# Graph attention layer: the weighted sum reads back the rows that the scores gathered, and GpSimd weighs them

**Profile.** The page is one execution under the profiler, slowest core; times in us unless marked ns, Lnnn a source line. Parts: engine busy times, 40 slices in busy tenths (PEclk is TensorE's granted clock), DMA queues, the critical chain, the costliest instruction groups (busy, mean ns, idle before and its releaser), DMA issues.

```text
span 4231.4 us, 105655 instructions
## 1 busy us (share of the span) xinstructions
PE 3480.5 (82%) x22515; PEld 2732.9 (65%) x22515; DVE 3142.4 (74%) x10271; ACT 1824.5 (43%) x4365; POOL 2933.9 (69%) x3022
## 2 busy tenths in 40 slices
PE   6899994888888888887888878888788888788885
PEld 4789883555556666665666656666566666566664
DVE  3666667777777777776888867788778788688886
ACT  3344443555552344443444434444434444344444
POOL 1777773777773777775777757777667777577774
PEclk8999997999998999998999989999999999899997
DMA  5677772666662555553555535555455555355553
GB/s 157 204 207 208 208 201 80 188 197 195 197 178 71 150 157 155 156 156 120 157 157 157 157 119 156 157 159 156 124 153 157 158 157 157 120 156 157 157 156 99
DMA packets 386781, 667.52 MB, mean 158 GB/s; under 512 B 73038, under 2 KB 212508, under 8 KB 386601
## 3 DMA queue, kind: packets, MB, share of 16 engines
q0 software_dynamic: 140960, 385.28, 32.5%
q1 hardware_dynamic: 229961, 253.59, 19.6%
q10 hardware_dynamic: 15808, 28.06, 1.7%
HBM read 609.56 MB, written 57.08 MB: 158 GB/s over the span
## 4 chain that ended last, share of the span: by engine, by line
POOL 29%; issue 19%; DMA 9%; PE 4%; DVE 3%; ACT 1%; DVEq 1%; POOLq 1%; ACTq 0%
POOL xg L1093 29%; DMA xg<-gcn_table,idx 9%; PE ps L1110 3%; PE ps L1127 1%; DVE acc L1278 1%; DVE idx L223 1%; DVE ring_a L1234 1%; PE ps L1118 0%; ACT xg L1177 0%; POOLq L1089 0%; DVE acc L1252 0%; ACT ring_b L1162 0%; DVE ring_c L1296 0%; ACT fifths L1039 0%; PE ps L1136 0%
## 5 line engine op out<-in xcount | busy, mean ns | idle before, releaser
L1093 POOL DMA_INDIRECT xg<-gcn_table,idx x2080 | 1976.3, 950 | 716.7 <-issue 669.2
L1162 ACT ACTIVATE ring_b<-ring_a,dinv_src 128x256 f32<-128x256 f32 x2080 | 1056.2, 508 | 1624.9 <-DVE ring_a L1234 1624.8
L1127 PEld LDWEIGHTS ps<-S,ring_b 128*128 128x128 f32 x8320 | 1138.3, 191 | 919.0 <-ACT ring_b L1162 621.5
L1127 PE MATMUL ps<-S,ring_b 128*128 128x128 f32 x8320 | 1399.6, 291 | 397.2 <-ACT ring_b L1162 301.0
L1118 PE MATMUL ps<-conv,attr_in 128*128 128x256 f32 x4160 | 1247.8, 382 | 2.6 <-DVE bwd_max L1216 2.6
L1234 DVE TENSOR_TENSOR ring_a<-ps,xg 128x256 f32<-128x256 f32 x2080 | 878.1, 422 | 359.5 <-DMA xg<-gcn_table,idx 332.2
L1252 DVE TENSOR_TENSOR acc<-acc,ps 128x256 f32 x2080 | 865.0, 416 | 167.3 <-PE ps L1127 157.5
L1230 DVE TENSOR_SCALAR S<-iota_f,dst_rel 128x128 f32<-128x128 f32 x2080 | 644.2, 310 | 7.3 <-issue 0.6
L1118 PEld LDWEIGHTS ps<-conv,attr_in 128*128 128x128 f32 x4160 | 635.1, 193 | 5.4 <-DVE bwd_max L1216 4.6
L213 POOL DMA_INDIRECT xg<-xl_table,idx x416 | 436.3, 1049 | 170.7 <-issue 111.3
L213 POOL DMA_INDIRECT xg<-x_l_rows,idx x416 | 400.1, 962 | 166.6 <-issue 113.2
(11 more groups left out here) (198 smaller groups left out, 3280.2 us busy)
## 6 DMA issues: line engine op xcount, KB each, us to landing
attr_in<-attr_T SPq DMA_DIRECT2D x520, 256.0 KB, 3.0
acc<-xr_table SPq DMA_DIRECT2D x416, 128.0 KB
xg<-gcn_table,idx POOLq DMA_INDIRECT x2080, 3.2
attr_T<-attr_out ACTq DMA_DIRECT2D x104, 256.0 KB
attr_in<-in_edge_attr SPq DMA_DIRECT2D x78, 256.0 KB
gcn_table<-bwd_max SPq DMA_DIRECT2D x125, 128.0 KB
xg<-x_l_rows,idx POOLq DMA_INDIRECT x416
xg<-xl_table,idx POOLq DMA_INDIRECT x416
```

Source lines behind the costliest of these rows:

```text
L1093: pool.indirect_dma_start(xg[:, c, 0:D], None, gcn_table, bass.IndirectOffsetOnAxis(ap=idx[:, c:c + 1], axis=0)).then_inc(cxg_in[c], 16)
L1127: last = nc.tensor.matmul(o[:, a * P:a * P + P], ring_b[:, c % RING, a * P:a * P + P], S[:, c % RING, :], start=True, stop=True)
L1162: nc.scalar.activation(ring_b[:, c % RING, :], ring_a[:, c % RING, :], ACT.Relu, scale=dinv_src[:, ds(k * NC + c, 1)]).then_inc(c_msg, 1)
```

**Old kernel.**

| | us |
|---|---|
| median of 3 runs (4234.64 to 4241.16) | 4236.55 |
| the profiled execution | 4233.19 |
| its span, first to last instruction | 4231.4 |
| block of the scores, about 110 to 647 | 537 |
| block of the weighted sum, about 699 to 1271 | 572 |
| a convolution layer, first of five, about 1345 to 1922 | 577 |

**Computes.**

```
x_l = (x @ W_l + b_l).reshape(n, 8, 32)
x_r = (x @ W_r + b_r).reshape(n, 8, 32)
x_j = x_l[src]                                   # one row of 256 per edge
g = leaky_relu(x_r[dst] + x_j, 0.2)
alpha = einsum('ehc,hc->eh', g, att) + log(edge_weight)[:, None]
ex = exp(alpha - segment_max(alpha, dst)[dst])
alpha = ex / (segment_sum(ex, dst)[dst] + 1e-16)
out = segment_sum(x_j * alpha[..., None], dst) + bias
```

```
msg = dinv[row] * dinv[col] * relu(xl[row] + edge_attr @ We[l] + be[l])    # row = src, col = dst
agg = zeros.at[col].add(msg)
```

**Modification.** The second gather goes away. In the scores block ScalarE issues, after each group of four tiles, a DMA that writes the group's 512 KB of gathered rows as they lie in `xg` to a new table in DRAM, `x_l_stash`. VectorE refills a group's indices one group later than before, and only once the group's write has landed (`stash_out`). In the weighted-sum block SyncE's queue reads a group back with one 512 KB DMA when TensorE is done with the group's last use, and GpSimd multiplies the rows by the weights in place, in `xg`. TensorE takes its weights straight from `xg`; `ring_a` is not used there any more. Of every four one-hots VectorE makes the first in one step, and ScalarE the other three. `xl_table` is dropped, so dinv moves to a table of its own for the first convolution layer, `gcn0_table` with rows of 257 words: that layer's gathers fetch dinv, and its VectorE waits for all four gathers of a group before the first tile of the group.

The core of the diff:

```diff
-        xl_table = nc.dram_tensor("xl_table", (NP, GW), F32).ap()
+        x_l_stash = nc.dram_tensor("x_l_stash", (NT // G, P, G * D), F32).ap()
+        gcn0_table = nc.dram_tensor("gcn0_table", (TT * P, GW), F32).ap()
...
-                    sp.dma_start(xl_table[rows, 0:D], stage[:, q, 0:D]).then_inc(gt_out[q], 16)
...
-                pipelined(act, [(5, onehot_T), (2, fifth)])
+                def keep_rows(k, c):
+                    if c % G == G - 1:
+                        g = c // G
+                        act.wait_ge(axg_in[g], 16 * G * (k + 1))
+                        act.dma_start(x_l_stash[ds(k * NG + g, 1), :, :].rearrange("k p e -> (k p) e"),
+                                      xgd[:, g * G:g * G + G, :].rearrange("p c d -> p (c d)")
+                                      ).then_inc(stash_out[g], 16)
+
+                pipelined(act, [(5, onehot_T), (2, fifth), (2, keep_rows)])
...
                 def refill(k, c):
                     if c % G == G - 1:
-                        next_indices(k, c // G, aidx_ready)
+                        g = (c // G - 1) % NG
+                        dve.wait_ge(stash_out[g], 16 * (k + (1 if g == NG - 1 else 2)))
+                        nc.vector.tensor_copy(idx[:, g * G:g * G + G],
+                                              src_idx[:, ds((k if g == NG - 1 else k + 1) * NC + g * G, G)]
+                                              ).then_inc(aidx_ready, 1)
...
-                gathers(pool, xl_table, GW, bidx_ready, bxg_in, 0)
+                def weigh(k, c):
+                    g = c // G
+                    if c % G == 0:
+                        wait_apart(pool, bxg_in[g], 16 * (k + 1))
+                        wait_apart(pool, bex_ready, k * NG + g + 1)
+                    rows = xgd[:, c, :].rearrange("p (h d) -> p h d", h=H)
+                    nc.gpsimd.tensor_tensor(rows, rows, ex_g[:, g, :, c % G].unsqueeze(2).to_broadcast([P, H, C]),
+                                            ALU.mult).then_inc(b_ready, 1)
+
+                pipelined(pool, [(0, weigh)])
...
                     for g in range(NG):
+                        sp.wait_ge(b_mm, G * (k * NG + g) + G)
+                        sp.dma_start(xgd[:, g * G:g * G + G, :].rearrange("p c d -> p (c d)"),
+                                     x_l_stash[ds(k * NG + g, 1), :, :].rearrange("k p e -> (k p) e")
+                                     ).then_inc(bxg_in[g], 16)
                         sp.wait_ge(bat_T, reuse(k * NG + g))
...
-                pipelined(dve, [(2, weigh), (0, load_bases), (0, add)])
+                pipelined(dve, [(8, weights), (3, onehot), (0, load_bases), (0, add)])
...
-                            pool.indirect_dma_start(xg[:, c, 0:D], None, gcn_table,
+                            pool.indirect_dma_start(xgd[:, c, :] if l else xg[:, c, :], None,
+                                                    gcn_table if l else gcn0_table,
...
+                        if l == 0 and c % G == 0:
+                            for i in range(G):
+                                dve.wait_ge(cxg_in[c + i], 16 * (l * KT + k + 1))
+                            nc.vector.tensor_copy(dinv_src[:, ds(k * NC + c, G)].unsqueeze(2), xg[:, c:c + G, D:GW])
```

More of the change, by code:

```diff
@@ L203, in bases, with gathers @@
                                                             skip_runtime_bounds_check_because="clamped to N - 1")[1]
-        def gathers(pool, table, width, idx_ready, arrived, layer):
+        def gathers(pool, table, idx_ready, arrived):
             with pool.Fori(0, KT) as k:
@@ L210, in gathers, with first_indices @@
                         if c == g * G:
-                            wait_apart(pool, idx_ready, (layer * (KT + 1) + k) * NG + g + 1)
-                        pool.indirect_dma_start(xg[:, c, 0:width], None, table,
+                            wait_apart(pool, idx_ready, k * NG + g + 1)
+                        pool.indirect_dma_start(xgd[:, c, :], None, table,
                                                 bass.IndirectOffsetOnAxis(ap=idx[:, c:c + 1], axis=0)
                                                 ).then_inc(arrived[g], 16)
-        def first_indices(idx_ready):
-            for g in range(NG):
+        def first_indices(idx_ready, groups=NG):
+            for g in range(groups):
                 nc.vector.tensor_copy(idx[:, g * G:g * G + G], src_idx[:, g * G:g * G + G]).then_inc(idx_ready, 1)
@@ L234, in program @@
         gx_T, gx_copy, gt_mm, gt_row = [ring_sem(n, 2) for n in ("gx_T", "gx_copy", "gt_mm", "gt_row")]
-        gt_out = [ring_sem(f"gt_out{q}", 48) for q in range(2)]
+        gt_out = [ring_sem(f"gt_out{q}", 32) for q in range(2)]
         aidx_ready, axg_in = sem("aidx_ready"), [sem(f"axg_in{g}") for g in range(NG)]
@@ L241, in program @@
         gx_done = ring_sem("gx_done", NC)
+        stash_out = [ring_sem(f"stash_out{g}", 16) for g in range(NG)]
         asc_copied = ring_sem("asc_copied", 2)
@@ L248, in program @@
         deg_done, root_done, dinv_done, dinv_out = [sem(n) for n in ("deg_done", "root_done", "dinv_done", "dinv_out")]
-        bidx_ready, bxg_in = sem("bidx_ready"), [sem(f"bxg_in{g}") for g in range(NG)]
+        bxg_in = [sem(f"bxg_in{g}") for g in range(NG)]
         bat_in = [sem(f"bat_in{g}") for g in range(NG)]
-        b_square, b_S, b_ready, b_mm, b_acc = [ring_sem(n) for n in ("b_square", "b_S", "b_ready", "b_mm", "b_acc")]
+        b_square, b_S_dve, b_ready = sem("b_square"), sem("b_S_dve"), sem("b_ready")
+        b_S_act, b_mm, b_acc = ring_sem("b_S_act", G - 1), ring_sem("b_mm", NC), ring_sem("b_acc")
         bex_ready = sem("bex_ready")
@@ L530, in _ @@
             def _(pool):
-                gathers(pool, x_l_rows, D, aidx_ready, axg_in, 0)
+                gathers(pool, x_l_rows, aidx_ready, axg_in)
             @block.sync
@@ L596, in fifth @@
                     nc.scalar.mul(fifths[:, c % RING, :], ps[2 + c % RING][:, 0:D], 0.2).then_inc(afifth, 1)
-                pipelined(act, [(5, onehot_T), (2, fifth)])
+                def keep_rows(k, c):
[6 more added lines that the diff above has]
+                pipelined(act, [(5, onehot_T), (2, fifth), (2, keep_rows)])
+                for g in range(NG):
+                    act.wait_ge(stash_out[g], 16 * (KT + 1))
             @block.vector
@@ L798, in product @@
                     n = k * NC + c
-                    pe.wait_ge(b_S, of(n))
-                    pe.wait_ge(b_ready, of(n))
+                    if c % G == 0:
+                        pe.wait_ge(b_S_dve, k * NG + c // G + 1)
+                    else:
+                        pe.wait_ge(b_S_act, act_tiles(k, c) + G - 1)
+                    pe.wait_ge(b_ready, n + 1)
                     pe.wait_ge(b_acc, reuse(n))
```

68 lines of the change are left out of this document (34 added, 34 removed).

**Predicted.** The prediction took GpSimd's gather issue to bound the scores, weighted sum and layers, with TensorE next in the weighted sum. Terms −6 − 115 + 22 + 2 + 3 = −94 gave 4139, adjusted to the runs' median 4143 us; range 4105 to 4220.

**Outcome.** New time over old: 0.9834, so faster.

Four runs of the changed kernel took 4159.19 to 4174.88 us, median 4169.06; four of the kernel before, 4234.64 to 4241.16, median 4238.49. The ratio is 0.9834, with a 95% interval of 0.9812 to 0.9857: faster by 1.7%, about 70 us. The forecast was 4143 us, so 26 us of the expected gain are missing. The runs of the changed kernel lie 15.7 us apart, those of the kernel before 6.5 us.

The account below looks back on a forecast made before the run.

Parts of the forecast that it names:

- tables: Table stores: one of three stores for each 128 nodes goes, −6 us.
- scores: Scores block: the added writes nearly fill the DMA engines, 1.32 us a tile against 1.267, +22 us.
- end of the scores, softmax: End of the scores block: it ends only when the last write has landed, +2 us.
- weighted sum: Weighted-sum block: rows come by plain DMA, TensorE sets the pace at 1.06 us a tile, −115 us.
- first layer: First layer: VectorE takes tiles in groups, three more tiles are left after the last landing, +3 us.
- The 11 us for stalls: Weighted sum: an estimate of 11 us for TensorE's waits and the slow clock at the start; lower bound 0.
- the loop from a group's use to its next: Scores: write, gather issue, landing and TensorE's four tiles take 16.2 to 21.3 us for 16 tiles; 0 to +26 us.
- Rival 1: Scores: DMA engines sustain only a 0.84 share, 1.50 us a tile, +97 us, total 4218 us; chance 0.20.
- rival 3: Scores: DMA share 0.84 and the dearer write price, 1.60 us a tile, slower than before at 4260 us; chance 0.07.
- scores over 570 us: Scores block: a length over 570 us in the changed profile was to show the forecast wrong, by DMA limits.
- rival 2: Weighted sum: GpSimd's multiplication becomes the bound at 1.18 us a tile, total about 4185 us; chance 0.12.
- rival 4: First layer: gathers of 257 words cost 38 us more, total 4181 us; chance 0.05.

Follow-up runs that it names:

- e4: The changed kernel with VectorE instead of GpSimd multiplying in the weighted sum; ratio 0.9857 to the kernel before.
- e5: The changed kernel with three extra, overwritten matmuls on TensorE before it waits for each group's gathers in the scores; ratio 0.9749 to the kernel before.
- e6: The changed kernel with writes sent from the node features and late refill not waiting for them; ratio 0.9883 to the kernel before.
- e1: The changed kernel without the writes and waits for them, late refill kept, plain table rows read back; ratio 0.9701 to the kernel before.
- e2: The changed kernel with refill at its old place and writes of the same size from the node features, not waited for; ratio 0.9729 to the kernel before.
- e10: The changed kernel with write after a group's first tile, refill at the old place after that write, three extra matmuls per group; ratio 0.9704 to the kernel before.

**Why the prediction was right or wrong.**

Measured on the two profiled executions, term by term:

| term | forecast | measured | from |
|---|---|---|---|
| tables | −6 | −9.7 | first gather 111.4 → 101.7 |
| scores | +22 | +68.2 | first to last gather 525.6 → 593.8 |
| end of the scores, softmax | +2 | +2.7 | last gather to the next block |
| weighted sum | −115 | −123 | 572.6 → 449.2, first issue to VectorE's end |
| first layer | +3 | +3.8 | 530.8 → 534.6 |
| sum | −94 | −58 | spans 4231.4 → 4173.2 |

**The weighted sum** went by its steps: TensorE bound it at 443.5/416 = 1.07 us a tile at a clock of 0.99, and GpSimd's multiplication took 640 ns (forecast 0.6 us). The 11 us for stalls were some 8 too many. The Trainium skill (GPSIMD Engine Reference, § Engine selection) has GpSimd half as fast as VectorE on two inputs. e4 measures 406 ns on VectorE, so the factor was 640/406 = 1.58 here, and as forecast GpSimd's slower multiplication did not matter under TensorE's pace. The place on VectorE, which that section recommends, was 13 us slower in this block (e4).

**The scores' term failed.** The step was "the loop from a group's use to its next is 16.2 to 21.3 us, 1.01 to 1.33 us a tile", with 1.32 taken. As a pace at full clock that number held. From 160 to 696 us GpSimd issued 372 gathers in 536 us. The 122 us at the low level, at 2.05 us a tile, are some 60 of these tiles; the other 312 took 414 us, 1.33 us a tile, and e5, at full clock throughout, ran at 1.326. But the step held TensorE's part of the loop at its old 1.17 us a tile. The waits that such a loop brings made the granted clock fall, and at the half level TensorE itself needs 2.05 us. In these 536 us, 60 × (2.05 − 1.33) = 43 us are the clock, which the sum did not have, and 372 × (1.33 − 1.267) = 23 us the loop. The bound of +26 was therefore no bound.

The Trainium skill (TensorE: Matmul & The Clock Gate, § HAM oscillation — how this bites in real kernels) describes a matmul kernel whose clock fell anew in its loop's passes because each pass waited for a DMA. This trace agrees: ten low stretches, each after such a wait, though not one after each, and none in e5, which filled them. The profile of before had a hint that went unused: its weighted sum, where TensorE also stood idle before its products, had a clock of 0.93:

```profile
L804 PE MATMUL ps<-S,ring_a 128*128 128x128 f32 x1664 | 300.6, 306 | 98.2 <-ACT S L835 43.5
```

That the loop's 1.32 us came so close is in part luck, for two of its parts were wrong. It was said to run through the write. But VectorE waited 0.2 us in all for writes, and e6, without that wait, has the same pace at full clock: 480 us with 144 at the low level (70 of 323 tiles) leave 336/253 = 1.33 us. And the third line of the earlier trace rows is not what it was taken for. It counts the 26 stores of `x_l_rows`, as its median, equal to that of the line above, could have told; in the changed kernel the same view says 1.7 us for them. That its 2.7 to 4.1 us roughly cover the gathers' landing measured below is chance.

What lengthens the loop can be counted in the timelines, as the n-th gather belongs to the n-th tile. In the kernel before, the first L557 of the 35th group starts at 292.11 us, and its last gather, the 140th, had ended on GpSimd 2.82 us earlier; in the changed kernel the first L560 of the 38th group starts 4.00 us after the end of the 152nd gather:

```profile
288.33 0.96 POOL L213 DMA_INDIRECT xg<-x_l_rows,idx  x1 [0.30 <-issue]
292.11 0.30 PE L557 MATMUL ps<-ident,xg 128*128 128x128 f32 x1 [0.77 <-DMA xg<-x_l_rows,idx]
...
302.61 0.95 POOL L215 DMA_INDIRECT xg<-x_l_rows,idx  x1 [0.30 <-issue]
307.56 0.30 PE L560 MATMUL ps<-ident,xg 128*128 128x128 f32 x1 [0.97 <-DMA xg<-x_l_rows,idx]
```

Over the groups 13 to 100 in which TensorE waited for a landing, the median from GpSimd's end to TensorE's start was 2.64 us before (2.45 to 2.86, 54 groups) and 3.75 after (2.69 to 4.79, 48 groups); without writes, in e1, it was 2.58. So with the writes beside them the gathers land about 1.1 us later. The late refill takes up the loop's slack: from the start of TensorE's last transpose of a group to the first gather into the same buffers it took at least 3.2 us with the old refill (e2), and at least 8.5 (e1) or 8.1 (changed kernel) with the late one. To this come the median time from first gather to use (7.3 us, or 8.8 to 9.2 with writes) and 3.6 us of use. By this estimate from the traces the loop of 16 tiles needs some 14 us as before, 16 with the writes alone (e2) and 19.4 with the late refill alone (e1). With both at full clock (e5: 8.0 us at least and 8.5 in the median, 8.9 and 3.6) it needs 20.6 to 21.1. GpSimd's own pace makes 16 × 1.267 = 20.3 us, and only the last sum is over it. That would be why the two parts cost time only together.

**The rivals.** Rival 1, a DMA share capped at 0.84, is refuted: e2 sustained 0.92 over 480 us and e10 0.94. Its pace of 1.50 us came close to the measured 1.43 for another reason, and a time of 4169 between it and the forecast would by itself have been read as half of it. The prediction's own sign for rivals 1 and 3, scores over 570 us, did appear (606 us), so that sign does not tell these rivals from a fallen clock; the other sign, VectorE waiting for writes, did not. Rivals 2 and 3 did not occur (GpSimd 640 ns a tile; 1.431 is under 1.55 us). Nor did rival 4: the first layer's gathers of 257 words have a median of 957 ns, as its gathers of 256 words had before, and the mean of all five layers is 951 ns, against 950. The measured 4169 us lies outside the forecast's own range (4105 to 4165) and inside the wide one only because that left room for rivals 1, 2 and 4, none of which occurred: luck.

**What to carry to other kernels.**

When a change shortens the run-ahead of a loop in which TensorE waits, the price is not only the wait: ask what the wait does to the granted clock, and what the loop is worth if TensorE takes twice as long in it. Two parts that cost 0.05 us a tile in sum when each was alone (a later refill, more DMA load) cost 0.16 to 0.19 us together, so try each alone and both before naming one. Add up the whole loop from the trace, too, and compare it with the pace of the engine that sets it: here either part alone stayed within the slack. Waiting by tile instead of by group, or work laid into the pause, gave the time back here; where the clock is already full, neither is worth anything.

**What the runs showed of the hardware.**

- Pauses of TensorE of 1.4 to 2.0 us were followed by the half clock within 2 us in ten cases out of fifteen, from 160 to 696 us. The stretch at half clock could last some 41 us with TensorE busy all the time; six of the ten were over after 3 to 7 us. What ends it, and what set the five other pauses apart, is open.
- 16 DMA engines were kept at a share of 0.92 to 0.94, 301 to 303 GB/s, over 480 us by gathers of 1 KB rows, plain loads and writes together, with a median gather instruction no longer than before (953 to 957 ns). What grew was the time to landing, from 2.6 us before to 3.75 us in the changed kernel, counted from the instruction's end.
- VectorE's one-hot in the weighted sum took 596 ns beside GpSimd's multiplications and 269 ns in e4, where GpSimd did nothing:

```profile
L892 DVE TENSOR_SCALAR S<-iota_f,dst_rel 128x128 f32<-128x128 f32 x104 | 62.0, 596 | 0.0
```

```profile
L879 DVE TENSOR_SCALAR S<-iota_f,dst_rel 128x128 f32<-128x128 f32 x88 | 23.6, 269 | 0.0
```

The Trainium skill (SBUF — State Buffer, § two separate sides) says that GpSimd and VectorE share a port, which one of them locks for a whole instruction when VectorE's operation is of certain kinds. The slowdown agrees with that; no run here shows the lock itself. It cost the block next to nothing, as TensorE was busy for 444 of 449 us there.
